# Cross attention with the values stationary and the probabilities split in two and moving

**Trace summary.** The page is one execution under the profiler, slowest core; times in us unless marked ns, Lnnn a source line. Parts: engine busy times, 40 slices in busy tenths (PEclk is TensorE's granted clock), DMA queues, the critical chain, the costliest instruction groups (busy, mean ns, idle before and its releaser), DMA issues.

```text
span 652.8 us, 12996 instructions
## 1 busy us (share of the span) xinstructions
PE 580.6 (89%) x5613; PEld 497.7 (76%) x5616; DVE 320.4 (49%) x611; ACT 183.9 (28%) x314; POOL 126.5 (19%) x140
## 2 busy tenths in 40 slices
PE   3879998976859897987987999999999999999978
PEld 3868754645647686886986899999999999888876
DVE  5475466484667736461615444444443534423531
ACT  2101235263203122131230523242324222433200
POOL 3103000006003464021053320040005000312300
PEclk9956599987978998979986999999999999989979
DMA  6678000204211114002121030012002200200000
GB/s 190 192 210 166 1 1 4 82 2 142 68 48 66 48 51 124 20 4 64 26 60 62 14 110 0 13 48 63 1 14 73 71 1 13 66 1 1 13 20 32
DMA packets 13992, 35.65 MB, mean 55 GB/s; under 512 B 1952, under 2 KB 6720, under 8 KB 13680
## 3 DMA queue, kind: packets, MB, share of 16 engines
q0 software_dynamic: 5760, 22.10, 10.5%
q1 hardware_dynamic: 6896, 9.58, 5.7%
q10 hardware_dynamic: 1280, 3.15, 2.0%
HBM read 28.66 MB, written 3.15 MB: 49 GB/s over the span
## 4 chain that ended last, share of the span: by engine, by line
PE 80%; DVE 8%; DMA 5%; issue 4%; ACT 2%; POOL 2%; SPq 0%; DVEq 0%; POOLq 0%; ACTq 0%
PE psB L607 13%; PE psA L301 11%; PE psA L302 10%; PE psA L303 10%; PE psA L615 4%; PE psA L616 3%; PE psA L617 3%; PE psA L336 3%; PE psA L321 3%; PE psB L349 2%; PE psA L318 2%; PE psB L301 1%; DMA scratch<-SG 1%; PE psB L302 1%; PE psB L303 1%
## 5 line engine op out<-in xcount | busy, mean ns | idle before, releaser
L1301 POOL TENSOR_TENSOR WL<-stage,WH 128x512 fp32r<-128x512 f32 (+1 forms) x59 | 73.3, 1270 | 238.0 <-ACT WH L723 237.9
L901 DVE TENSOR_REDUCE small<-psA 128x1 f32<-128x384 f32 x128 | 67.0, 555 | 75.1 <-PE psA L336 75.1
L607 PEld LDWEIGHTS psB<-VX,PTS 128*128 128x128 f32 x768 | 97.2, 191 | 3.1
L607 PE MATMUL psB<-VX,PTS 128*128 128x97 f32 x768 | 96.6, 272 | 0.0
L842 ACT ACTIVATE PTS<-psA 128x512 f32<-128x512 f32 x96 | 57.0, 597 | 115.6 <-PE psA L617 115.3
L301 PE MATMUL psA<-HH,WH 128*128 128x256 f32 (+1 forms) x160 | 50.3, 314 | 5.4 <-DVE HL L908 5.4
L302 PE MATMUL psA<-HL,WH 128*128 128x256 f32 (+1 forms) x160 | 48.4, 302 | 0.0
L303 PE MATMUL psA<-HH,WL 128*128 128x256 f32 (+1 forms) x160 | 48.1, 301 | 0.0
L615 PE MATMUL psA<-STK 97*128 97x512 f32 x96 | 44.0, 458 | 0.0
L908 DVE TENSOR_TENSOR STK<-psA,STK 128x512 fp32r<-128x512 f32 (+1 forms) x28 | 15.4, 558 | 58.0 <-ACT STK L811 31.7
L879 DVE TENSOR_REDUCE MX<-psA 128x2 f32<-128x512 f32 (+1 forms) x48 | 32.0, 690 | 18.9 <-PE psA L321 18.9
(11 more groups left out here) (252 smaller groups left out, 1205.5 us busy)
## 6 DMA issues: line engine op xcount, KB each, us to landing
stage<-in_wxq POOLq DMA_DIRECT2D x4, 768.0 KB, 5.1
stage<-in_wxo POOLq DMA_DIRECT2D x4, 768.0 KB, 5.1
stage<-in_ctxn POOLq DMA_DIRECT2D x2, 1024.0 KB, 7.7
STK<-scratch ACTq DMA_DIRECT2D x4, 512.0 KB, 8.0
STK<-scratch SPq DMA_DIRECT2D x4, 512.0 KB, 9.7
stage<-in_ctxt POOLq DMA_DIRECT2D x2, 1024.0 KB, 5.6
STK<-STK SPq DMA_DIRECT2D x30, 64.0 KB, 2.1
stage<-in_wq POOLq DMA_DIRECT2D x4, 256.0 KB, 6.0
```

Of the source, the lines that this page charges most:

```text
L607: last = pe.matmul(place[("o4", kv, b, i)][:, h * (XD + 1):(h + 1) * (XD + 1)], pt[:, j, i * P:(i + 1) * P], vx(b)[:, st, kv, :], start=s ...
L901: dve.tensor_reduce(small[:, n:n + 1], place[("s4", kv, b, n)][:, 0:384], AX, ALU.max).then_inc(*ev("m4", kv, b, n))
L1301: ins = pool.tensor_tensor(out=WL[slot][:, o:to], in0=STAGE[n % 2][:, o:to], in1=plain(WH[slot][:, o:to]), op=ALU.subtract)
```

**Starting point.**

| | before |
|---|---|
| median of 3 runs | 652.57 us (652.2 to 653.08) |
| profiled execution, its own time | 654.58 us |
| its span in the trace | 652.8 us |
| TensorE busy (products) | 580.6 us, 89% |
| VectorE busy | 320.4 us, 49% |
| ScalarE busy | 183.9 us, 28% |
| GpSimd busy | 126.5 us, 19% |
| mean granted TensorE clock | 0.914 |

**Task.**

```python
def _L1_xattn_ref(latents, context, Wq, Wk, Wv, Wo):
    H, KV, HD = (16, 4, 96)
    hidden = jnp.concatenate([context, latents], axis=1)      # 768 keys
    q = (latents @ Wq.T).reshape(b, q_len, H, HD)
    k = (hidden @ Wk.T).reshape(b, s_len, KV, HD)
    v = (hidden @ Wv.T).reshape(b, s_len, KV, HD)
    ...
    scores = jnp.einsum('bkgqd,bksd->bkgqs', q, k) / sqrt(HD)
    attn = jax.nn.softmax(scores, axis=-1)
    out = jnp.einsum('bkgqs,bksd->bkgqd', attn, v)
    ...
    return out @ Wo.T
```

**Patch.**

- The values product: values (97 columns) are the weights, split in high and low; the probabilities move, 512 columns, split in high and low; three fp32r products for each tile. The result has the head's columns on partitions and the tokens in the free dimension, so the head turns are gone.
- ScalarE takes the exponential twice, once rounded to fp32r and once in float32; VectorE subtracts to get the low part. Three slots for probabilities instead of six.
- The sums lie in one row of 512. They are moved by DMA to 32 partitions x 16, inverted there, sent to DRAM, and read back to 96 partitions; then the result is multiplied. The fourth head of each group is moved by DMA to rows 96 to 127.
- The values' projection leaves a low part too, a VectorE subtraction for each of 12 tiles.
- `out4` of a unit stands after the ninth tile of the unit after instead of before its first. The splits of the weights and the tail (`ffn1a`, `ffn1b`) are reordered, and the output weights are packed in another order. Buffers of the first layer share memory with the low values.

```diff
-        SCHEDULE += [("q4", *new, 0)]
-        SCHEDULE += [("turn4", *old)]
-        SCHEDULE += [("q4", *new, 1)]
-        SCHEDULE += [("out4", *old)]
+    if old:
+        SCHEDULE += [("sum4", *old, 1)]
+    if new:
+        SCHEDULE += [("q4", *new, 0), ("q4", *new, 1)]
+    if final:
+        SCHEDULE += [("turn", 5, 0)]
+    if old:
+        SCHEDULE += [("rec4", *old, 1)]
...
+    if final:
+        SCHEDULE += [("ffn1a", 0), ("nrm4", *old, 0), ("nrm4", *old, 1), ("dn", 0), ("low4", *old, 0), ("low4", *old, 1), ("ffn1b", 0, 0), ("out4", *old), ("norm", 5, 1), ("ffn1b", 0, 1)]
     if now:
         SCHEDULE += [("att4", *now, new, 0, 2)]
...
+        if old:
+            SCHEDULE += [("nrm4", *old, 0)]
+        SCHEDULE += [("att4", *now, new, 2, 3)]
+        if old:
+            SCHEDULE += [("low4", *old, 0)]
+        SCHEDULE += [("w", name) for name in weights]
+        SCHEDULE += [("att4", *now, new, 3, 5)]
+        if old:
+            SCHEDULE += [("nrm4", *old, 1)]
+        SCHEDULE += [("att4", *now, new, 5, 6)]
+        if old:
+            SCHEDULE += [("low4", *old, 1)]
+        SCHEDULE += [("att4", *now, new, 6, 9), ("sum4", *now, 0)]
+        if old:
+            SCHEDULE += [("out4", *old)]
...
+        SCHEDULE += [("att4", *now, new, 9, 12)]
     if new:
         SCHEDULE += [("mrow4", *new)]
...
+    if now:
+        SCHEDULE += [("rec4", *now, 0)]
+SCHEDULE += [("turn", 5, 1), ("ffn1a", 1), ("dn", 1), ("ffn1b", 1, 0), ("ffn1b", 1, 1)]
...
 # TensorE, att4
                     def values4(s):
                         hp, st = divmod(s, 6)
-                        pt = slot4(st)
-                        pe.wait_ge(*on("e4", kv, b, s))
-                        for i in range(NI):
-                            for j in range(2):
-                                h = 2 * hp + j
-                                last = pe.matmul(place[("o4", kv, b, i)][:, h * (XD + 1):(h + 1) * (XD + 1)], pt[:, j, i * P:(i + 1) * P], vx(b)[:, st, kv, :],
-                                                 start=s == 0 and j == 0, stop=st == 5, skip_group_check=True)
-                        last.then_inc(*ev("p_o4", kv, b, s))
+                        if st == 0:
+                            bank(pe, ringB, ("o4", kv, b, hp), ("on4", kv, b, hp))
+                        o = place[("o4", kv, b, hp)][0:XD + 1, :]
+                        pe.wait_ge(*on("h4", kv, b, s))
+                        pe.matmul(o, vx(b)[:, st, kv, :], high4(s), start=st == 0, stop=False)
+                        pe.matmul(o, vl(b, st)[:, kv, :], high4(s), start=False, stop=False)
+                        pe.wait_ge(*on("l4", kv, b, s))
+                        pe.matmul(o, vx(b)[:, st, kv, :], low4(s), start=False, stop=st == 5).then_inc(*ev("p_o4", kv, b, s))
...
-                elif what == "turn4":
-                    kv, b = k
-                    for i in range(NI):
-                        pe.wait_ge(*on("on4", kv, b, i))
-                        t = bank(pe, ringA, ("ot4", kv, b, i), ("ot4_low", kv, b, i))
-                        for c in range(3):
-                            last = pe.transpose(t[:, c * P:(c + 1) * P], ON[:, i * 384 + c * P:i * 384 + (c + 1) * P], ident[:, :])
-                        last.then_inc(*ev("p_ot4", kv, b, i))
...
 # ScalarE, att4
+                    for s in range(s0, s1):
+                        if s >= 3:
+                            act.wait_ge(*on("p_o4", kv, b, s - 3))
...
                         act.wait_ge(*on("p_t4", kv, b, s))
-                        act.activation(slot4(s % 6), place[("t4", kv, b, s)][:, :].rearrange("p (h q) -> p h q", h=2), ACT.Exp,
-                                       scale=SX_SCALE).then_inc(*ev("e4", kv, b, s))
+                        act.activation(high4(s), place[("t4", kv, b, s)][:, :], ACT.Exp, scale=SX_SCALE).then_inc(*ev("h4", kv, b, s))
+                        act.activation(exp4(s), place[("t4", kv, b, s)][:, :], ACT.Exp, scale=SX_SCALE).then_inc(*ev("e4", kv, b, s))
+                elif what == "sum4":
+                    act.wait_ge(*on("p_o4", kv, b, 6 * hp + 5))
+                    act.activation(rb4(kv, b, hp)[XD:XD + 1, :], place[("o4", kv, b, hp)][XD:XD + 1, :], ACT.Copy).then_inc(*ev("sum4", kv, b, hp))
...
 # VectorE, att4
+                    for s in range(s0, s1):
+                        if other:
+                            maxima4(dve, *other, (4 * s + 2) // 3, (4 * s + 6) // 3)
+                        dve.wait_ge(*on("e4", kv, b, s))
+                        low(low4(s), exp4(s), high4(s), ("l4", kv, b, s))
+                elif what == "rec4":
+                    dve.wait_ge(*on("d_sum4", kv, b, hp))
+                    dve.reciprocal(sums4[:, hp, 1, :], sums4[:, hp, 0, :]).then_inc(*ev("rec4", kv, b, hp))
+                elif what == "nrm4":
+                    dve.wait_ge(*on("d_rb4", kv, b, hp))
+                    dve.tensor_tensor(out=ON[0:XD, hp * 512:(hp + 1) * 512], in0=place[("o4", kv, b, hp)][0:XD, :], in1=rb4(kv, b, hp)[0:XD, :],
+                                      op=ALU.mult).then_inc(*ev("on4", kv, b, hp))
...
 # SyncE's queue
+                elif what == "sum4":
+                    sp.wait_ge(*on("sum4", kv, b, hp))
+                    sp.dma_start(sums4[:, hp, 0, :], rb4(kv, b, hp)[XD:XD + 1, :].rearrange("o (p f) -> o p f", f=16)).then_inc(*ev("d_sum4", kv, b, hp, by=16))
+                elif what == "rec4":
+                    sp.wait_ge(*on("rec4", kv, b, hp))
+                    sp.dma_start(scratch4[hp].rearrange("(p f) -> p f", f=16), sums4[:, hp, 1, :]).then_inc(*ev("d_rec4", kv, b, hp, by=16))
+                    sp.wait_ge(*on("d_rec4", kv, b, hp))
+                    sp.dma_start(rb4(kv, b, hp)[0:XD, :], scratch4[hp].partition_broadcast(XD)).then_inc(*ev("d_rb4", kv, b, hp, by=16))
```

More of the change, by code:

```diff
@@ L40 @@
          ("ctxt0", 4, 512, 2), ("wxk", 4, 384, 0), ("wxv", 4, 384, 1), ("ctxt1", 4, 512, 2)]
-ITEMS += [(f"{n}{kv}", r, c, (2 + 2 * kv + j) % 3) for kv in range(KV) for j, (n, r, c) in enumerate([("wxq", 4, 384), ("wxo", 3, 512)])]
-ITEMS += [("wdown", 4, 512, 1), ("worg", 4, 512, 2), ("wup", 4, 512, 0)]
+ITEMS += [("wxq0", 4, 384, 2), ("wxo0", 3, 512, 0), ("wxq1", 4, 384, 2), ("wxq2", 4, 384, 2), ("wxo1", 3, 512, 0), ("wxq3", 4, 384, 2),
+          ("wxo2", 3, 512, 0), ("worg", 4, 512, 2), ("wxo3", 3, 512, 0), ("wdown", 4, 512, 1), ("wup", 4, 512, 5)]
 LOW_ON_VECTOR = ("wq0", "wq1", "wv1", "wk1")
@@ L96 @@
+        SCHEDULE += [("att4", *now, new, 5, 6)]
[4 more added lines that the diff above has]
+            SCHEDULE += [("out4", *old)]
         if n == len(UNITS4):
-            SCHEDULE += [("w", "worg")]
-        SCHEDULE += [("att4", *now, new, 2, 4)]
+            SCHEDULE += [("norm", 5, 0)]
+        SCHEDULE += [("att4", *now, new, 9, 12)]
     if new:
         SCHEDULE += [("mrow4", *new)]
-SCHEDULE += [("w", "wup"), ("ffn1a", 0), ("norm", 5, 1), ("ffn1b", 0), ("turn", 5, 1), ("ffn1a", 1), ("ffn1b", 1)]
+    if now:
+        SCHEDULE += [("rec4", *now, 0)]
@@ L156, in program, with carve @@
         WL = [sb(f"WL{n}", [P, 2048], F32R) for n in range(3)]
-        WH += [STK[:, 2048:2592], STK[:, 3136:3648]]
-        WL += [STK[:, 2592:3136], sb("WL4", [P, 512], F32R)]
+        at = (nc.sbuf_base + 31) // 32 * 32
+        VLX = sb("VLX", [P, 2716], F32R)
+        EARLY = nc.alloc_sbuf_tensor_at("EARLY", [P, 2716], F32, offset=at)
+        carved = [0]
+        def carve(shape, dt=F32):
+            cols = math.prod(shape[1:]) // (2 if dt == BF16 else 1)
+            o = carved[0]
+            carved[0] = o + cols
+            flat = (VLX if dt == F32R else EARLY)[0:shape[0], o:o + cols]
+            flat = flat.bitcast(BF16) if dt == BF16 else flat
+            names = "abcd"[:len(shape) - 1]
+            return flat.rearrange(f"p ({' '.join(names)}) -> p {' '.join(names)}", **dict(zip(names, shape[1:]))) if len(shape) > 2 else flat
+        WH += [STK[:, 2048:2592], STK[:, 3136:3648], STK[:, 0:2048]]
+        WL += [STK[:, 2592:3136], carve([P, 512], F32R), STK[:, 2048:4096]]
+        at = (nc.sbuf_base + 31) // 32 * 32
         PTS = sb("PTS", [P, 3072])
+        PTR = nc.alloc_sbuf_tensor_at("PTR", [P, 3072], F32R, offset=at)
         PT = [PTS[:, n * 1536:(n + 1) * 1536] for n in range(2)]
+        at = (nc.sbuf_base + 31) // 32 * 32
         VX = sb("VX", [P, 5184])
+        VXR = nc.alloc_sbuf_tensor_at("VXR", [P, 5184], F32R, offset=at)
         SG = sb("SG", [P, 2048], F32R)
         ON = sb("ON", [P, 1024])
[L164 to L167, removed]
+        KS0 = carve([P, B, T], F32R)
+        KL0 = carve([HD, B, T], F32R)
+        V0 = carve([P, B, NI, 3 * HD])
+        ONE0 = carve([P, 3 * HD])
         MT = sb("MT", [NH, T], F32R)
-        MX = sb("MX", [P, B, NI, NH])
+        MX = carve([P, B, NI, NH])
         NMX = sb("NMX", [P, B, 4, NI * 8])
@@ L172, in program @@
         identb = sb("identb", [P, P], BF16)
[L173 to L176, removed]
+        onesb = carve([P, P], BF16)
```

(165 more changed lines are left out.)

36 lines of the change are left out of this document (6 added, 30 removed).

**Predicted.** TensorE was taken to set the time through cross attention. Savings of 17, 3 and 5 us make 25, against 9 us of added cost: 652.6 - 25 + 9, about 636 us, 8 in 10 between 626 and 648; faster 0.86.

**Outcome.** Slower: a run takes 9.5% more time than it did.

The changed kernel takes 715.93 us (710.73 to 717.36, 4 runs) beside 652.83 us before: a ratio of 1.0953 (1.0893 to 1.1012), 63 us slower where a gain of 17 was forecast. Its profiled execution took 717.33 us, with a span of 715.2.

A forecast was written before the change was run, and what follows sets the result against it.

The forecast's parts named there:

- the sums' transfers have half a unit of slack, except in the last one: Transfers of the softmax sums in cross attention: claimed covered by half a unit of slack in all units but the last; no time added.
- what is added to run beside TensorE: Per attention tile: 1.19 us of ScalarE and about 1.3 of VectorE, mostly beside some 1.6 us of TensorE.
- The prediction's own way to be slower: Unit ends: waits, with weight splits queued on ScalarE, reach 4 us a unit, 32 against 25, some 660 us; slower 0.10.
- the price of the products: Values products of a key tile: three of 0.23 us, 0.69, replace 0.87, saving 0.18 us on 96 tiles, 17 us.
- the turns: Head turns in cross attention: 0.66 us for each of 8 units, removing them gives 5 us.
- the 3.1 forecast: TensorE's gain per attention unit in us: the forecast saving of 25 us over 8 units.
- the subtraction: VectorE's added subtraction for each attention tile, priced at 558 ns by the like of L908.
- the wait at the ends of units: Unit ends in attention: longer chain behind a score, moved output product, less covered mask row; 1 to 1.5 us a unit, 8 to 12.
- 1 us for the value projections: Value projections: their extra subtractions cost 1 us.
- the sum of 9: Total cost in us set against the 25 us saved: unit-end waits and the value projections' subtractions.
- The reordered tail, called even,: Tail of the kernel after attention: its reordering was taken to neither gain nor lose time.

**Why the prediction was wrong.**

**The main cause.** TensorE stands in front of the output product of every unit until the transfer of the fourth head's rows lands: 26.0 us in 8 waits, up to 5.3, and after the five longest its products run for some microseconds at 0.43 us instead of 0.23, the lower clock. With the output product three tiles later, and nothing else changed, the kernel took 679.7 us instead of 715.9: 36 of the 63 us lost, or 32 of 55 counted from the first score tile of attention to the end, which leaves out that the changed kernel's profiled execution got there 7 us late. The size comes from the trace too: 24 us of waits gone, and some 10 for the clock (the 18 products of a unit took 6.6 us after a wait of 4.4 us and 4.4 us after one of 1.4, five times about 2), less 4.0 us of a new wait for the norm in the tail, gives some 31.

**The step that failed: "the sums' transfers have half a unit of slack, except in the last one".** The prediction took what is added to run beside TensorE, and with these words put the way from the sums to the output product at nothing. It looked at when the sums come back, and never followed the result from there to the output product, which waits for it. Between them lie the normalising, a copy on ScalarE, a subtraction, and three transfers of 64 KB, issued one after another at 0.6 us and landing in 2.0 us at best; and VectorE and ScalarE do their part in the middle of the next unit's tiles. The output product stands after nine tiles, 14.7 us behind the first, and the transfer made TensorE wait 1.4 us there even for the first unit's rows, which had no load beside them. In the five units whose transfer had a load beside it the waits were 3.7 to 5.3 us.

**Three things made it later; the prediction set none of them against that wait.**
- The load of the next weights is issued 0.3 to 0.9 us ahead of it in five units, and beside it the transfer takes 4.2 to 5.9 us instead of 2.0. With these loads put off until half of the output product was done, it took 2.0 us everywhere, the waits fell to 13.0 us, and the kernel took 693.5 us. The Trainium skill (DMA: Bandwidth & Descriptors, "Issuing engines are not separate DMA queues") says that transfers started by different engines run on the same DMA engines and interleave; these two, one from GpSimd's queue and one from SyncE's, agree with it.
- The doubled exponential and the subtraction fill ScalarE's and VectorE's in-order streams ahead of it. With the low part left out the waits were 17.3 us and the kernel took 686.1 us.
- VectorE stands still at the start of each unit for the chain of small transfers of the sums (18.0 us over 7 waits), so the second half of the sums had no half unit of slack at all. With that inversion moved behind the second tile the kernel took 705.7 us, but TensorE waited as long for the transfer (25.3 us).

These overlap and don't add up to a sum.

**The prediction's own way to be slower was near, with the wrong place.** It was put as waits at the ends of units with weight splits queued on ScalarE, some 660 us. TensorE's waits at the ends are small (0.2 to 0.6 us in most units, 2.7 at the start of the last and 1.1 at its end), but the splits did matter once: in the last unit ScalarE waited 8.2 us for the load of the last weights among the tiles and TensorE 11.1 us for ScalarE. With that split behind the tiles the kernel took 707.0 us.

**Right: the price of the products.** Three products of 0.23 us replace 0.87, and the turns are gone. With the output product, the inversion and the last split all moved, the kernel took 672.2 us; TensorE ran at full clock through seven units, and a unit was 1.1 us shorter than before at the mean instead of the 3.1 forecast. The three products cost what was forecast; part of the rest went into waits for ScalarE behind a weight split (0.6 to 1.0 us in five units), and the remainder lies in short gaps at the start and the end of a unit, as the trace has it; no run tested that. Even so the kernel stays 19 us slower than before. In the profiled executions, which are 14 us apart, attention is 3.9 us shorter, but the tail, which now holds the last output product and a wait of 4.9 us for the norm behind it, is 16.5 us longer, and the head 1.4.

**Mis-sized: the subtraction** that makes the low part, 762 ns at the mean (616 to 1606) instead of the 558 of the like that reads PSUM. **Taken low: the wait at the ends of units.** It was put at 8 to 12 us, and with 1 us for the value projections the sum of 9 uses its lower end.

**The reordered tail, called even,** is 6.4 us longer; which part of the reordering does it was not tested.

**What to carry to other kernels.**

An operation that comes off the bottleneck engine and goes through two other in-order engines and a transfer has to be priced to the instruction that waits for its end, with the transfers that run beside it; "it runs beside" holds only as far as the consumer's place in the order allows. Here each stall of TensorE of 3.7 us or more was paid for twice, once in time and once, by about 2 us, in the clock after it. When a change shortens the bottleneck and lengthens such a chain, try the consumer three tiles later before judging the change: here that one move was worth 32 to 36 us.

**What was not expected of the hardware.**

- A transfer of 64 KB within SBUF that lands in 2.0 us alone takes 4.2 to 5.9 us beside a load of 768 KB or 1 MB.
- After a wait of TensorE of 3.7 to 5.3 us the products ran at 0.43 us for 3.4 to 5.5 us and then again at 0.23. After waits of 1.4 to 2.3 us they mostly kept 0.23; with the loads put off, two of the eight, of 1.6 and 1.5 us, were still followed by about eight products at the lower pace, and the longest, of 2.3 us, was not. So the length of the wait alone did not settle it.
- A VectorE subtraction with both inputs in SBUF takes 0.62 us in the clear and up to 1.61 beside GpSimd's subtractions; with all three moves two of them took 7.70 us (one of them 6.1) while GpSimd made five. The Trainium skill (SBUF — State Buffer, "SBUF: two separate sides") says that VectorE's operations with two SBUF inputs and GpSimd's that read SBUF lock each other out of a shared port for a whole instruction. The trace agrees, and shows VectorE passed over for several of GpSimd's instructions.
